# First layer's output stretch: groups of 13 node tiles on VectorE, or quads of 4 turned by TensorE

### What does this kernel compute?

```python
def _layernorm(x, axis=-1, eps=1e-05):
    m = jnp.mean(x, axis=axis, keepdims=True)
    v = jnp.var(x, axis=axis, keepdims=True)
    return (x - m) / jnp.sqrt(v + eps)
# in layer 0, batch is all zeros, so mean and var are one row of 128 each
out_c = out - mean[batch] * gn_mean_scale
var = jax.ops.segment_sum(out_c * out_c, batch, num_segments=G) / cnt
y = out_c / jnp.sqrt(var[batch] + GN_EPS) * gn_weight + gn_bias
return jax.nn.elu(y)
...
x = _layernorm(x + _L0_gnn_ref(x, edge_index, batch0, ...), axis=-1)
x = _layernorm(x + _L1_gnn_ref(x, src, dst, edge_type_32, ...), axis=-1)
```

### Which lines change?

Stage 3 now goes in 98 quads of 4 tiles. TensorE transposes the four tiles of `conv` into a PSUM bank, so that features lie on the partitions and scale and shift are one number per partition. ScalarE applies them in one operation, with 1 taken from the shift (`y - 1`). VectorE takes `min(y - 1, -1)`, ScalarE the exponential of that plus 1, and VectorE adds `max(y - 1, -1)`: together elu(y). For each tile TensorE then adds, in PSUM, `x` by a product with the identity and elu(y), turned back, by another. Statistics are taken from PSUM, GpSimd makes both row factors, ScalarE scales and shifts from PSUM, and GpSimd starts the store instead of SyncE. Partitions now hold runs of four consecutive rows of DRAM instead of 13. The diff, with most of the lines that are taken out cut, and the bookkeeping of semaphores too:

```diff
@@ -409,6 +414,24 @@
             if whole < quad_tiles(q):
                 pairs.append((tile[0:TAIL, whole, :], dram[N - TAIL:N, :]))
             return [(a, b) if load else (b, a) for a, b in pairs]
+
+        def run_quad(dram, q, tile, load):
+
+            whole = min(4, (N - 4 * q * P) // P)
+            pairs = [(tile[:, 0:whole, :], dram[4 * q * P:(4 * q + whole) * P, :].rearrange("(p t) d -> p t d", t=whole))]
+            if whole < quad_tiles(q):
+                pairs.append((tile[0:TAIL, whole, :], dram[N - TAIL:N, :]))
+            return [(a, b) if load else (b, a) for a, b in pairs]
+
+        def conv_rows(q):
+            return quad((0, 1)[q % RING // 3], q % 3)
+
+        def skip_rows(q):
+            return quad((2, 3)[q % RING // 3], q % 3)
+
+        def quad_columns(q):
+
+            return quad_tiles(q) * P - (P - tile_rows(4 * q + quad_tiles(q) - 1))
         edge_rows = lambda a, o=0: a[o:o + FULL_E].rearrange("(p t) -> p t", t=ET)
@@ -561,16 +584,17 @@
             end_stage(sp, 2)
-            def load_nx(i, s, rows, tiles):
...
+            def load_nx(q):
+                if q >= RING:
+                    sp.wait_ge(nx_t, q - RING + 1)
+                for to, part in run_quad(conv_d, q, conv_rows(q), True):
+                    sp.dma_start(to, part).then_inc(r["n_in"][q % RING], 16)
+                if q >= RING:
+                    sp.wait_ge(nx_z, q - RING + 1)
+                for to, part in run_quad(x, q, skip_rows(q), True):
+                    sp.dma_start(to, part).then_inc(r["n_in"][q % RING], 16)
+            for q in range(QUADS):
+                load_nx(q)
             end_stage(sp, 3)
             for l in range(LAYERS):
@@ -689,15 +713,30 @@
                 for to, part in node_quad(conv_d, q, quad(10, q % 3), False):
                     pool.dma_start(to, part).then_inc(r["nh_out"][q % 3], 16)
             for k in range(3):
+                pool.wait_ge(r["nh_out"][k], merged_counts["nh_out"][k])
+            end_stage(pool, 2)
+
+            def inverse_row_deviation(q):
+                n, k = quad_tiles(q), q % 3
+                pool.wait_ge(nx_v, q + 1)
+                if q >= 3:
+                    pool.wait_ge(nx_ok, q - 2)
+                pool.tensor_scalar(norm[:, k, 1, 0:n], moments[:, k, 0:n, 0], -1.0, None, ALU.mult)
+                st.did(pool.tensor_tensor(norm[:, k, 0, 0:n], norm_arg[:, k, 0:n], neg_half[:, 0:n], ALU.pow))
+                st.wait()
+                pool.tensor_tensor(norm[:, k, 1, 0:n], norm[:, k, 1, 0:n], norm[:, k, 0, 0:n], ALU.mult).then_inc(nx_n, 1)
+
+            def save_nx(q):
+                pool.wait_ge(nx_ok, q + 1)
+                for to, part in run_quad(x1_d, q, quad(8, q % 3), False):
+                    pool.dma_start(to, part).then_inc(r["nh_out"][q % 3], 16)
+            for q in range(QUADS + 2):
+                if q < QUADS:
+                    inverse_row_deviation(q)
+                if q >= 2:
+                    save_nx(q - 2)
+            for k in range(3):
                 pool.wait_ge(r["nh_out"][k], counts_before(0)["nh_out"][k])
-            end_stage(pool, 2)
...
             end_stage(pool, 3)
             for l in range(LAYERS):
@@ -891,6 +930,35 @@
                     sums(2 * u - 2)
                     sums(2 * u - 1)
             end_stage(pe, 2)
+
+
+            pe.transpose(psum[6][:, 0:P], gn_scale[:, :], ident[:, :])
+            pe.transpose(psum[6][:, P:2 * P], gn_shift[:, :], ident[:, :]).then_inc(gc_ps, 1)
+
+            def turn_conv(q):
+                pe.wait_ge(r["n_in"][q % RING], merged_counts["n_in"][q % RING] + 32 * (q // RING + 1 + (q == QUADS - 1)))
+                if q >= 2:
+                    pe.wait_ge(nx_y, q - 1)
+                for t in range(quad_tiles(q)):
+                    rows = tile_rows(4 * q + t)
+                    last = pe.transpose(psum[q % 2][:, t * P:t * P + rows], conv_rows(q)[0:rows, t, :], ident[0:rows, 0:rows])
+                last.then_inc(nx_t, 1)
+
+            def turn_terms(q):
+                to = psum[2 + q % 4]
+                pe.wait_ge(nx_w, q + 1)
+                if q >= 4:
+                    pe.wait_ge(nx_ok, q - 3)
+                for t in range(quad_tiles(q)):
+                    rows, at = tile_rows(4 * q + t), slice(t * D, (t + 1) * D)
+                    pe.matmul(to[0:rows, at], ident[0:rows, 0:rows], skip_rows(q)[0:rows, t, :], start=True, stop=False)
+                    last = pe.matmul(to[0:rows, at], quad(7, q % 3)[:, t, 0:rows], ident[:, :], start=False, stop=True)
+                last.then_inc(nx_z, 1)
+            for q in range(QUADS + 2):
+                if q < QUADS:
+                    turn_conv(q)
+                if q >= 2:
+                    turn_terms(q - 2)
             end_stage(pe, 3)
             for l in range(LAYERS):
@@ -1118,24 +1186,39 @@
             end_stage(act, 2)
-            def elu_part(i, s, rows, tiles):
...
+            act.wait_ge(gc_ps, 1)
+            act.activation(gn_cols[:, :], psum[6][:, 0:2 * P].rearrange("p (k d) -> p k d", k=2)[:, :, 0], ACT.Copy).then_inc(gc_cp, 1)
+            act.wait_ge(gc_cp, 1)
+
+            def scaled(q):
+                m = quad_columns(q)
+                act.wait_ge(nx_t, q + 1)
+                if q >= 3:
+                    act.wait_ge(nx_w, q - 2)
+                act.activation(work[4][:, (q % 3) * 512:(q % 3) * 512 + m], psum[q % 2][:, 0:m], ACT.Identity,
+                               bias=gn_cols[:, 1:2], scale=gn_cols[:, 0:1]).then_inc(nx_y, 1)
+
+            def elu_exp(q):
+                at = slice((q % 3) * 512, (q % 3) * 512 + quad_columns(q))
+                act.wait_ge(nx_m, q + 1)
+                act.activation(work[6][:, at], work[5][:, at], ACT.Exp, bias=ones[:, 0:1]).then_inc(nx_e, 1)
+
+            def normalised(q):
+                k = q % 3
+                act.wait_ge(nx_n, q + 1)
+                after(act, r["nh_out"][k], merged_counts["nh_out"][k] + 16 * (q // 3))
+                for t in range(quad_tiles(q)):
+                    rows = tile_rows(4 * q + t)
+                    last = act.activation(quad(8, k)[0:rows, t, :], psum[2 + q % 4][0:rows, t * D:(t + 1) * D], ACT.Identity,
+                                          bias=norm[0:rows, k, 1, t:t + 1], scale=norm[0:rows, k, 0, t:t + 1])
+                last.then_inc(nx_ok, 1)
+            for q in range(QUADS + 3):
+                if q < QUADS:
+                    scaled(q)
+                if 1 <= q <= QUADS:
+                    elu_exp(q - 1)
+                if q >= 3:
+                    normalised(q - 3)
             end_stage(act, 3)
             for l in range(LAYERS):
@@ -1631,58 +1714,51 @@
             st.wait()
             st.did(dve.tensor_tensor(d2, k_, gn_scale[:, :], ALU.mult))
             st.wait()
-            dve.tensor_tensor(gn_shift[:, :], gnb_b[:, :], d2, ALU.subtract).then_inc(gn_ok, 1)
+            dve.scalar_tensor_tensor(gn_shift[:, :], gnb_b[:, :], -1.0, d2, ALU.add, ALU.subtract).then_inc(gn_ok, 1)
             dve.wait_ge(gn_ok, 1)
             end_stage(dve, 2)
-            def row_stats(z, rows, tiles, arg):
...
+            def negative(q):
+                at = slice((q % 3) * 512, (q % 3) * 512 + quad_columns(q))
+                dve.wait_ge(nx_y, q + 1)
+                if q >= 3:
+                    dve.wait_ge(nx_e, q - 2)
+                dve.tensor_scalar(work[5][:, at], work[4][:, at], -1.0, None, ALU.min).then_inc(nx_m, 1)
+
+            def elu_terms(q):
+                at = slice((q % 3) * 512, (q % 3) * 512 + quad_columns(q))
+                dve.wait_ge(nx_e, q + 1)
+                if q >= 3:
+                    dve.wait_ge(nx_z, q - 2)
+                dve.scalar_tensor_tensor(work[7][:, at], work[4][:, at], -1.0, work[6][:, at], ALU.max, ALU.add).then_inc(nx_w, 1)
+
+            def sum_stats(q):
+                dve.wait_ge(nx_z, q + 1)
+                for t in range(quad_tiles(q)):
+                    rows = tile_rows(4 * q + t)
+                    last = dve.bn_stats(bn6[0:rows, t, :], psum[2 + q % 4][0:rows, t * D:(t + 1) * D])
+                st.did(last)
+
+            def sum_variance(q):
+                n, k = quad_tiles(q), q % 3
+                st.wait()
+                if q >= 3:
+                    dve.wait_ge(nx_n, q - 2)
+                for t in range(n):
+                    rows = tile_rows(4 * q + t)
+                    last = dve.bn_aggr(moments[0:rows, k, t, :], bn6[0:rows, t, :])
+                st.did(last)
+                st.wait()
+                dve.tensor_scalar(norm_arg[:, k, 0:n], moments[:, k, 0:n, 1], EPS, None, ALU.add).then_inc(nx_v, 1)
+            for q in range(QUADS + 2):
+                if q >= 2:
+                    sum_stats(q - 2)
+                if q < QUADS:
+                    negative(q)
+                if q >= 2:
+                    sum_variance(q - 2)
+                if 1 <= q <= QUADS:
+                    elu_terms(q - 1)
```

(39 more changed lines are left out.)

### What does the profiler show before the change?

The page is one execution under the profiler, slowest core; times in us unless marked ns, Lnnn a source line. Parts: engine busy times, 40 slices in busy tenths (PEclk is TensorE's granted clock), DMA queues, the critical chain, the costliest instruction groups (busy, mean ns, idle before and its releaser), DMA issues. The chain is left out here.

```text
span 4574.4 us, 61828 instructions
## 1 busy us (share of the span) xinstructions
PE 2910.8 (64%) x15684; PEld 2179.3 (48%) x15684; DVE 2736.8 (60%) x8255; ACT 1848.1 (40%) x4235; POOL 2082.2 (46%) x2242
## 2 busy tenths in 40 slices
PE   4677667676664565565000388888677788886776
PEld 4666666666664333332000144444576444444665
DVE  4555555555554555555888566666343566665888
ACT  2333333333332222221666444445333444443677
POOL 5556655565552011111233466665122666662566
PEclk8888888888887777777555699999899899997999
DMA  3334333343332444443455233333687233333998
GB/s 86 93 94 105 96 94 99 90 105 95 94 93 60 126 123 118 116 123 112 172 200 201 100 86 85 84 86 83 204 249 231 74 90 85 85 84 114 276 297 257
DMA packets 736199, 579.03 MB, mean 127 GB/s; under 512 B 70803, under 2 KB 679908, under 8 KB 735860
## 3 DMA queue, kind: packets, MB, share of 16 engines
q1 hardware_dynamic: 619108, 373.60, 27.8%
q0 software_dynamic: 74848, 182.04, 14.5%
q10 hardware_dynamic: 41904, 19.54, 1.6%
HBM read 366.47 MB, written 208.43 MB: 126 GB/s over the span
## 5 line engine op out<-in xcount | busy, mean ns | idle before, releaser
L1707 DVE SCALAR_TENSOR_TENSOR work<-bank,coef,work 128x128 f32<-128x128 f32 x2400 | 661.4, 342 | 475.7 <-ACT work L1156 298.8
L914 PE MATMUL bank<-basis_s,work 128*128 128x512 f32 x1600 | 799.6, 623 | 23.8 <-issue 17.6
L677 POOL DMA_INDIRECT work<-in_x_dram,slot_src x400 | 409.1, 1023 | 467.2 <-PE bank L768 319.4
L710 POOL DMA_INDIRECT work<-x_d,slot_src x400 | 385.5, 964 | 232.8 <-issue 106.3
L710 POOL DMA_INDIRECT work<-h_d,slot_src x400 | 389.4, 973 | 217.0 <-issue 106.2
L880 PE MATMUL bank<-work,ones 128*128 128x512 f32 x392 | 295.3, 922 | 274.9 <-ACT work L1097 274.9
L677 POOL DMA_INDIRECT work<-in_x_dram,slot_dst x400 | 399.1, 998 | 122.9 <-issue 122.9
L1393 DVE SCALAR_TENSOR_TENSOR work<-work 128x512 f32<-128x512 f32 x198 | 137.3, 693 | 496.1 <-issue 206.0
L914 PEld LDWEIGHTS bank<-basis_s,work 128*128 128x128 f32 x1600 | 290.8, 203 | 245.3 <-issue 230.2
L905 PE MATMUL bank<-ident,work 128*128 128x128 f32 x800 | 122.7, 277 | 435.0 <-DMA work<-x_d,slot_src 421.6
L780 PE MATMUL bank<-w_lr,work 128*128 128x128 f32 x800 | 210.7, 355 | 278.7 <-ACT work L989 240.0
(11 more groups left out here) (250 smaller groups left out, 6967.9 us busy)
## 6 DMA issues: line engine op xcount, KB each, us to landing
w_d<-work SPq DMA_DIRECT2D x800, 62.5 KB
work<-x_d SPq DMA_DIRECT2D x194, 256.0 KB, 3.9
work<-w_d SPq DMA_DIRECT2D x594, 64.0 KB, 2.8
w_d<-work SPq DMA_DIRECT2D x400, 66.9 KB
work<-conv_d SPq DMA_DIRECT2D x30, 832.0 KB, 5.9
work<-in_x_dram SPq DMA_DIRECT2D x30, 832.0 KB, 7.5
x_d<-work SPq DMA_DIRECT2D x30, 832.0 KB, 3.8
work<-in_x_dram SPq DMA_DIRECT2D x97, 256.0 KB
```

The source lines that it names most:

```text
L677: pool.indirect_dma_start(quad(k, i % 3)[:, c, :], None, x, bass.IndirectOffsetOnAxis(ap=table[:, a:a + 1], axis=0)).then_inc(e_in[i % 3], 16)
L710: pool.indirect_dma_start(quad(0, i % 3)[:, c, :], None, (x1_d, h1_d)[l], bass.IndirectOffsetOnAxis(ap=slot_src[:, a:a + 1], axis=0)).then ...
L914: pe.matmul(psum[YBANKS[k % 5]][:, :], quad(1, i % 2)[:, c, :], basis_s[:, l, :, :].rearrange("k b n -> k (b n)"), start=True, stop=True). ...
L1707: ins = dve.scalar_tensor_tensor(o, psum[YBANKS[k % 5]][:, b * D:(b + 1) * D], coef[:, i, l, c, b:b + 1], o, ALU.mult, ALU.add)
```

### How long did it take before?

| what | value |
|---|---|
| median of 3 runs | 4591.93 us |
| profiled execution | 4576.26 us, its span 4574.4 us |
| busy over the whole span | PE 64%, DVE 60%, ACT 40%, POOL 46% |
| stage 3, about 2175 to 2575 us; in 2280 to 2330 us: busy of 50 us | PE 0.00, DVE 44.17, ACT 31.01, POOL 16.11 |
| the same: granted TensorE clock, DMA share, GB/s | 0.50, 0.52, 190 |
| last stage, 4400 to 4500 us: PE busy, clock, DMA share, GB/s | 71.54 of 100 us, 0.98, 0.99, 296 |
| 4100 to 4200 us: PE busy, clock | 60.38 of 100 us, 0.81 |

### What happened to the run time?

Slower: a run takes 2.7% more time than it did.

The kernel with the change took 4702.24 us (median of 10 runs, 4677.92 to 4722.0) against 4580.28 us for the kernel before (10 runs on the same chip): a ratio of 1.0269, 95% interval 1.0239 to 1.0299. It is slower, by 122 us. The forecast was slower, 4650 us, in a range of 4605 to 4705.

The account below looks back on a forecast made before the run. Stage 3 was taken to be bound by VectorE and TensorE alternating: 2.45 + 1.95 + 0.2 = 4.6 us a turn, 98 turns 451 us, about 460 with ends, 60 us more than before; predicted 4650 us, range 4605 to 4705.

Parts of the forecast that it names:

- such a ring: Stage 3: VectorE and TensorE take turns on the same quad, so their times add to 4.6 us a turn.
- VectorE's relief: Stage 3: VectorE's work falls to about 2.45 us a quad, 240 us for 98 quads, but the alternation with TensorE outweighs this.
- The turn at full clock: Stage 3, one quad: VectorE 2.45 us, eight TensorE products 1.8 us near full clock, two handovers of 0.1 us.
- two handovers: Stage 3: passing work between VectorE and TensorE twice a turn, at 0.1 us each.
- The minimum: Stage 3: VectorE's minimum, estimated at 0.4 us a quad, between another 128x512 pass and a small operation.
- The clock: Stage 3: eight products taken at 1.95 us instead of 1.8, with the clock 0.81 at some 60% of busy time.
- stage of rest: Ahead of the new stage 3: TensorE was taken to come from rest at clock 0.50.
- The ends: Stage 3, filling and draining: 389 us becomes about 400 before, 451 us becomes about 460 after.
- The sum: Stage 3: 98 turns of 4.6 us make 451 us, with the ends about 460, 60 us more than before.
- The way to the other side: Stage 3: cheap minimum, overlapping statistics, full clock: 3.8 us a turn, 382 us, 4575 us; faster by over 0.2%: chance 0.07.

### Why was the prediction right, and which term was too small?

**The main cause.** In the new stage VectorE ends each turn with the elu terms of a quad and begins the next with the statistics of the same quad, between which TensorE must do eight products. The two engines take turns and their times add to 4.46 us a quad at full clock, while each has only about 2.3 us of work. TensorE, which waits 1.8 us of each turn, also fell to its lower clock again and again, and in such a ring every microsecond that its products take longer counts: 5.16 us a quad in the mean, against 4.0 before (12.98 us for a group of 13 tiles). Of the 122 us, 68 are the lower clock and 43 the taking turns itself. With nothing altered but VectorE's order, the statistics put behind the next quad's elu terms, stage 3 fell from 530.2 to 375.1 us, and the program from 1.0269 to 0.992 of the kernel before. Some 68 us of this are the clock, which rose as well; with the clock kept up in the old order the stage took 462.1 us, so the order by itself is worth 87.

**That VectorE's relief is worth nothing here: right.** VectorE went from 44 to 23 us busy in 50 us, and the stage went from 408.0 to 530.2 us. The forecast said that the gain would be lost in a mutual wait of VectorE and TensorE; the statistics' wait for the products was 165.6 us in 300, the products' wait for the elu terms 102.2.

**The turn at full clock: right, in part because two errors cancel.** VectorE's work was put at 2.45 us, eight products near full clock at 1.8 and two handovers between the engines at 0.2 (no row was given for these), together 4.45; the trace has 4.46 in 38 of 97 turns, and in nearly all of them once the clock stays up. But VectorE's part is 2.31 us, 0.14 less, and TensorE's with the handovers 2.14 us, 0.14 more. The handover to TensorE alone took 0.05 us, from the end of the elu terms at 2403.25 to the first product at 2403.30. The minimum, estimated at 0.4 us, took 0.41. With four of the eight products left out the full-clock turn was 3.56 us, shorter by just those four. That ScalarE (put near 2.9 us a quad) and the transfers fit beside this ring was right too: ScalarE was busy 28.4 of 50 us, 2.9 us a turn, and the DMA share was 0.47.

**The clock: the term that was mis-sized.** The forecast took TensorE to come from a stage of rest, pointed at a stretch with a granted clock of 0.81, and allowed 1.95 us instead of 1.8 for the eight products, 0.15 us a turn, 15 us in all. The stage of rest is the one that the change replaces: from 2110 to 2140 us, just ahead of the new stage 3, TensorE was at work with a granted clock of 0.73. And the loss was no matter of the start. The granted clock was 0.72 to 0.83 in every 50 us from 2180 to 2630 us, a mixture of 2.4 and 1.2 GHz, and the wait for the products was 3.67 us in a turn at the low level against 2.14. The mean turn is 5.16 us, so the clock costs 0.70 us a turn, 68 us, over four times what was allowed. The step that failed was to stretch the eight products by 8% only: the forecast's own 0.81 would have made 2.2 us of them (an estimate, 1.8/0.81), and in 59 of 97 turns some or all of them ran at 1.2 GHz. In a ring all of that extra time goes into the turn. With eight transposes of no use added to TensorE's wait, the clock went to 1.00 and stage 3 fell by 68 us to 462.1 us.

The Trainium skill, in "TensorE: Matmul & The Clock Gate", Part 1, "What's actually happening", says that "the default state is throttled, and activity releases the throttle"; the run with the added transposes agrees: in the window from 2280 to 2330 us the granted clock went from 0.83, with TensorE busy 32.26 us, to 1.00 with 37.94.

**The ends: too small for both.** The forecast allowed some 10 us for filling and draining on either side. Before it is 19 us (408.0 less the 389), after it is 29.6: 14.5 us from `gn_shift` to the first statistics, as load, transpose, scale, minimum, exponential, elu terms and products must each run once, and 15.1 us from the last statistics to the next stage.

**The sum, and luck in the number.** 97 turns of 4.46 us are 433 us, the clock adds 68 and the ends 30: 530 us. Before it was 389 and 19, 408 us. So of the 122 us the alternation at full clock is 43, the clock 68, the ends 11. The forecast had 60 for all, half of that. The time of 4702.24 us lies within the range of 4605 to 4705 by 3 us only, and 1.0269 times the 4591.93 us from which the forecast started would be 4715 us, outside. The side and the mechanism were foreseen; that the size fell inside was luck.

**The way to the other side.** It was said that with statistics that overlap and a full clock a turn might be 3.8 us. At full clock it is 4.46, so that way was closed: the products start no less than 0.22 us apart. The other order reached 3.55 us with the same instructions, by taking the products out of series.

### What carries over to other kernels?

When work moves from a full engine to an idle one, follow one piece of data through the order in which each engine issues its instructions. If an engine's last operation of a turn feeds another engine, whose result is the first thing that it needs in the next turn, the two run in series, and busy shares like the 46% and 65% of this stage, with no other engine near full, are the sign of it; put an independent piece of work between the two. A TensorE that works in short bursts between waits may also run them at half clock, and in a ring that loss counts in full, so price the products at both levels.

### What did the runs show of the hardware that was not expected?

- Eight added transposes of no use in each quad made the stage 68 us shorter (530.2 to 462.1 us), by the clock: 0.72 to 0.83 before, 1.00 with them.
- The clock fell though TensorE's waits were short, 1.8 us in the mean, and it did so again and again in a steady loop: turns of 4.46 us are mixed with longer ones, up to 6.19 us, through the whole stage.
- VectorE's minimum with one input from SBUF took 0.41 us for 128x512 in f32, its sum of two inputs of that size 0.69. The Trainium skill, in "VectorE: DVE Perf Modes", section "Mode 2×_2P — use both read ports for one tensor", says that an operation with one source in SBUF gives two results a cycle in f32 too, and one with two tensors can't; the two durations agree.
- A small operation of GpSimd, the negation of 128x4 numbers, takes 0.59 us where it starts during VectorE's sum of two inputs, and 0.22 us where VectorE rests. It is so throughout from 2200 to 2500 us: 0.59 us in all 58 cases of the first kind in the kernel with the change, 0.22 or 0.23 us in 75 of the second with the statistics later. From the GpSimd timelines of the change, and of the kernel with the statistics later:

```profile
2402.75 0.59 POOL L724 TENSOR_SCALAR norm<-moments 128x4 f32<-128x4 f32 x1 [1.92 <-DVE norm_arg L1752]
```

```profile
2300.78 0.22 POOL L724 TENSOR_SCALAR norm<-moments 128x4 f32<-128x4 f32 x1 [0.89 <-DVE norm_arg L1752]
```

It ended at 2403.34, just behind the sum, which ran from 2402.56 to 2403.25. That it was held by the sum is read from these times and was not tried.
